# Attention and expert kernel: the scatter behind the next unit's first gathers, biases in small rounds, weight loads in 2 KB descriptors

### What is the reference?

```python
x = x + layernorm(attention(layernorm(x)))      # T 2048, C 1024, 16 heads, causal
z = layernorm(layernorm(x))                     # then an expert block, E = 8, top 2:
mask = sum(one_hot(topi, E) * topv[..., None])  # the two largest softmax weights
w = mask / sum(mask)
hid = gelu(einsum('bth,ehf->btef', z, W1) + b1) # HF 2048
outs = einsum('btef,efh->bteh', hid, W2) + b2
x1 = x; u = layernorm(x1)                       # the expert block's own input
x = x1 + layernorm(u + sum(outs * w[..., None]))
```

### Which lines change?

In GpSimd's order of issue the scatter of unit u-1 moves from ahead of the gathers of b2 and of the next W1 halves to behind them. The biases of the units' experts, before computed in five rounds of eight units ahead of the first result, are computed in ten rounds of four units, one ahead of the first turned tokens and then one per unit; their scratch tile is halved and moved off the third staging tile, so that the SP queue's third load waits for them no longer. The staged weight loads are cut into descriptors of 512 float32 instead of rows of 2048.

```diff
--- before.py
+++ after.py
@@ -257,7 +257,7 @@
         W2s = [vt("W2a", [128, 16384], BF16, 32 * KB), vt("W2b", [128, 16384], BF16, 96 * KB)]
         lst = vt("lst", [128, 16 * NU], F32, 128 * KB)
         yb = [vt("yb%d" % i, [128, 1024], F32, (132 + 4 * i) * KB) for i in range(2)]
-        b1t = vt("b1t", [128, 1024], F32, 140 * KB)
+        b1t = vt("b1t", [128, 512], F32, 184 * KB)
         b2s = [vt("b2a", [128, 1024], F32, 160 * KB), vt("b2b", [128, 1024], F32, 148 * KB)]
         hT = [vt("hT%d" % i, [128, 2048], BF16, (152 + 4 * i) * KB) for i in range(2)]
         zg = [vt("zg%d" % i, [128, 1024], BF16, (164 + 2 * i) * KB) for i in range(4)]
@@ -434,14 +434,12 @@
             for r in range(1, NRUN):
                 for k in range(NPC):
                     n = NPC * (r - 1) + k
-                    if n == 2:
-                        e.wait_ge(s_b1, 5)
                     if n >= 3:
                         e.wait_ge(s_cv, n - 2)
                     src = w1_in if k < 8 else w2_in
                     r0 = r * 256 + (k % 8) // 4 * 128
-                    e.dma_start(out=wst[n % 3][:, :], in_=src[r0:r0 + 128, k % 4 * 2048:k % 4 * 2048 + 2048]
-                                ).then_inc(s_ws[n % 3], 16)
+                    e.dma_start(out=wst[n % 3][:, :], in_=src[r0:r0 + 128, k % 4 * 2048:k % 4 * 2048 + 2048],
+                                max_dma_last_dim=512).then_inc(s_ws[n % 3], 16)
                 if r >= 2:
                     e.wait_ge(s_y, CAP * (r - 1))
                     e.dma_start(out=b2s[r % 2][:, :], in_=bass.AP(tensor=b2_in.tensor, offset=r * C,
@@ -589,13 +587,13 @@
                 same = n if n < NU and n % CAP else None
                 if u + 5 < NU:
                     list_gather(u + 5)
-                if u >= 1:
-                    y_scatter(u - 1)
-                    if u % CAP:
-                        b2_gather(u)
+                if u % CAP:
+                    b2_gather(u)
                 if same:
                     w_gather(same, 0)
                     w_gather(same, 1)
+                if u >= 1:
+                    y_scatter(u - 1)
                 if u + 3 < NU:
                     z_gather(u + 3)
                 if same:
@@ -957,7 +955,7 @@
                 if u == 0:
                     e.wait_ge(s_b1a, 16)
                 else:
-                    e.wait_ge(s_b1, u // 8 + 1)
+                    e.wait_ge(s_b1, u // 4 + 1)
                 b1 = b1p if u else b1a
                 if u >= 2:
                     e.wait_ge(s_m2, 16 * (u - 1))
@@ -1383,23 +1381,29 @@
                     e.wait_ge(s_ws[n % 3], 16 * (n // 3 + 1))
                     e.tensor_copy(dst[:, k % 8 * 2048:k % 8 * 2048 + 2048], wst[n % 3][:, :]).then_inc(s_cv, 1)
 
-            for u in range(4):
+            def biases(k):
+                e.tensor_tensor(ap(b1t, 0, [[128, 4], [8, 16], [1, 8]]), ap(oneh, 32 * k, [[8, 4], [0, 16], [1, 8]]),
+                                ap(b1a, 0, [[0, 4], [1, 16], [16, 8]]), ALU.mult)
+                e.drain()
+                e.reduce_sum(b1p[:, 64 * k:64 * (k + 1)], ap(b1t, 0, [[8, 64], [1, 8]]), axis=AX).then_inc(s_b1, 1)
+                e.drain()
+
+            tokens(0)
+            e.wait_ge(s_b1a, 16)
+            biases(0)
+            for u in range(1, 3):
                 tokens(u)
             turned(0)
+            tokens(3)
             tokens(4)
-            e.wait_ge(s_b1a, 16)
-            for k in range(5):
-                e.tensor_tensor(ap(b1t, 0, [[128, 8], [8, 16], [1, 8]]), ap(oneh, 64 * k, [[8, 8], [0, 16], [1, 8]]),
-                                ap(b1a, 0, [[0, 8], [1, 16], [16, 8]]), ALU.mult)
-                e.drain()
-                e.reduce_sum(b1p[:, 128 * k:128 * (k + 1)], ap(b1t, 0, [[8, 128], [1, 8]]), axis=AX).then_inc(s_b1, 1)
-                e.drain()
             u_stored(e)
             for u in range(NU):
                 r, i = u // CAP, u % CAP
                 casts(u)
                 if u + 1 < NU:
                     turned(u + 1)
+                if u + 1 < NU // 4:
+                    biases(u + 1)
                 e.wait_ge(s_b2r[r % 2], 16 * (r // 2 + 1))
                 if i:
                     e.wait_ge(s_b2g[r % 2], 16 * ((CAP - 1) * (r // 2) + i))
```

### What did one profiled run look like?

How to read it: one execution, slowest core, us unless ns; L and a number is a source line. 1 busy time by engine, 2 the same in 40 slices (tenths; PEclk the granted TensorE clock), 3 DMA queues, 4 the chain that set the end, 5 groups by cost and what they waited for, 6 DMA issues and landing times.

```text
span 1534.3 us, 31321 instructions; the slowest of 8 cores (1477.1 to 1534.3 us)
## 1 busy us (share of the span) xinstructions
PE 1184.1 (77%) x10006; PEld 673.9 (44%) x10099; DVE 739.9 (48%) x1592; ACT 611.4 (40%) x1877; POOL 391.4 (26%) x343
## 2 busy tenths in 40 slices
PE   3799998889989898145787787877888778788820
PEld 1333233222323233134565665655566556566610
DVE  4666766764545555755343344243443434422228
ACT  0346657666687787311222222221222122222227
POOL 2000000000000001234444344354353543433310
PEclk9899999899999999567999899998999999989865
DMA  9904202211434145259858677498574885838267
GB/s 204 152 3 111 76 35 78 77 50 49 95 86 105 50 105 132 98 142 274 253 144 257 179 216 231 145 279 241 171 255 139 274 262 152 262 84 262 29 157 309
DMA packets 76362, 238.64 MB, mean 156 GB/s; under 512 B 29936, under 2 KB 33392, under 8 KB 60656
## 3 DMA queue, kind: packets, MB, share of 16 engines
q1 hardware_dynamic: 36224, 187.70, 36.4%
q0 software_dynamic: 39984, 48.93, 18.4%
HBM read 756.34 MB, written 53.22 MB: 528 GB/s over the span
## 4 chain that ended last, share of the span: by engine, by line
PE 49%; DMA 26%; DVE 8%; issue 6%; ACT 4%; DVEq 4%; POOL 2%; another core or an unknown queue 1%; ACTq 0%; POOLq 0%; SPq 0%
PE pb L820 16%; DMA W1b<-w,idx 11%; DMA W1a<-w,idx 10%; PE pb L631 7%; PE pb L832 6%; PE pb L687 5%; PE pb L714 5%; PE pb L640 3%; PE pb L719 3%; PE pb L650 3%; DMA WV<-wv 2%; DVEq L988 2%; ACT slab L878 2%; DMA b2a<-b2h,idx 1%; ACT hT L969 1%
## 5 line engine op out<-in xcount | busy, mean ns | idle before, releaser
L969 ACT ACTIVATE hT<-pb,b1p 128x128 bf16<-128x128 f32 x624 | 176.6, 370 | 604.5 <-PE pb L820 576.2
L878 ACT ACTIVATE slab<-pb 128x512 bf16<-128x512 f32 (+3 forms) x896 | 315.8, 482 | 184.8 <-PE pb L687 181.3
L522 POOL DMA_INDIRECT tab<-dat,posi x24 | 24.2, 1010 | 486.2 <-DVE posi L1077 482.6
L832 PE MATMUL pb<-W2a,hT 128*128 128x512 bf16 x620 | 137.1, 379 | 2.2 <-DMA W2a<-w,idx 1.2
L832 PE MATMUL pb<-W2b,hT 128*128 128x512 bf16 x620 | 137.1, 379 | 1.5 <-issue 0.5
L820 PE MATMUL pb<-zTa,W1a 128*128 128x128 bf16 x1536 | 106.7, 239 | 37.8 <-DMA W1a<-w,idx 26.6
L714 PE MATMUL pb<-slab,VS 128*64 128x512 bf16 (+3 forms) x640 | 124.5, 375 | 12.9 <-DVE slab L1159 10.8
L571 POOL DMA_INDIRECT accd<-yb,toki x40 | 85.4, 2135 | 181.1 <-DVE yb L1413 118.0
L820 PE MATMUL pb<-zTb,W1b 128*128 128x128 bf16 x1536 | 98.6, 228 | 33.0 <-DMA W1b<-w,idx 20.3
L820 PEld LDWEIGHTS pb<-zTa,W1a 128*128 128x128 bf16 x1536 | 102.9, 108 | 44.6 <-issue 43.7
L719 PE MATMUL pb<-slab,FS 128*64 128x512 bf16 (+3 forms) x640 | 117.2, 354 | 0.0
(11 more groups left out here) (276 smaller groups left out, 1742.5 us busy)
## 6 DMA issues: line engine op xcount, KB each, us to landing
wst<-w SPq DMA_DIRECT2D x112, 1024.0 KB
x1f<-x1d SPq DMA_DIRECT2D x4, 2048.0 KB
accf<-accd SPq DMA_DIRECT2D x8, 1024.0 KB, 15.5
y<-accf SPq DMA_DIRECT2D x16, 512.0 KB, 5.5
xt<-x SPq DMA_DIRECT2D x15, 512.0 KB, 5.0
x1d<-xt SPq DMA_DIRECT2D x14, 512.0 KB, 2.8
accd<-at SPq DMA_DIRECT2D x12, 512.0 KB, 3.9
xr<-x SPq DMA_DIRECT2D x10, 512.0 KB, 5.9
```

What stands on the lines that cost most here:

```text
L832: r = e.matmul(PB[2 * (u % 2) + hs][:, :], hT[u % 2][:, fc * 128:(fc + 1) * 128], W2s[h][:, fc * 1024 + hs * 512:fc * 1024 + hs * 512 + 51 ...
L878: r = e.activation(slab[it % 4][:, hp * 512 + a0:hp * 512 + a1], PB[2 * (it % 2) + hp][:, a0:a1], AF.Exp, bias=float(bias), scale=0.125)
L969: e.activation(hT[u % 2][:, fc * 128:(fc + 1) * 128], PB[bk][:, c0:c0 + 128], AF.Gelu, bias=b1[:, n:n + 1], scale=1.0).then_inc(s_ge, 1)
```

### What were the times without the change?

| | us |
|---|---|
| time, median of 3 (lowest to highest) | 1535.05 (1533.39 to 1565.75) |
| profiled execution, its own time | 1535.88 |
| span of its slowest core (0); others | 1534.3; 1477.1 to 1516.5 |
| TensorE busy, share | 1184.1, 77% |
| VectorE busy, share | 739.9, 48% |
| chain that ended last: TensorE, DMA | 49%, 26% |
| SP queue (q1): packets, MB, share of 16 engines | 36224, 187.70, 36.4% |
| GpSimd queue (q0): the same | 39984, 48.93, 18.4% |
| one run of five units, 886 to 988 us: TensorE busy; granted clock; DMA share | 79.40; 0.92; 0.71 |

### What was predicted before the run?

The prediction took the expert stage to be paced by TensorE, waiting for the first product's weight gathers. From 1535 us it took 50 for those waits and 12 for the stage's start: 1473 us, range 1435 to 1518.

### Did it help?

Run time went down by 4.5%.

| | before | after |
|---|---|---|
| time, us (median, 4 runs each) | 1534.22 | 1459.8 (1453.99 to 1465.72) |
| profiled execution: own time; span of its slowest core | 1535.88; 1534.3 | 1462.02; 1460.5 (core 5) |
| median span of the eight cores | 1500.0* | 1453.5 |

Ratio 0.9552, 95% interval 0.9458 to 0.9645: faster. So the size is 2 to 5% by the slowest core, and the two ratios differ by more than their intervals.

What follows compares the result with a forecast made beforehand.

Steps and rivals of the forecast that it cites:

- What bounds the stage: Expert stage: TensorE sets the pace but waits 117.6 us in all for gathers of the first product's weights.
- The scatter ahead and the SP queue's 8 KB packets make the gather late: GpSimd queue, expert stage: both together explain why TensorE resumes only 14.9 us after the scatter's issue.
- The gather lands in 5 to 9 us: First product's weights: the gather lands that soon after the change, so most of the 14.9 us wait goes.
- The change shortens the SP queue's turns: Staged weight loads: turns of the SP queue go from 8 KB packets to 2 KB, the bytes stay.
- the way by which the kernel might get slower: 2 KB packets cost more engine time, casts and turned tokens come late, W2 gathers wait behind the scatter: 1550 us.
- Of the 117.6 us, 50 come back: TensorE's waits for the first product's gathers: 40 to 45% counted back, 50 us.
- A run of five units can't get under 85 to 90 us: Expert stage: at a DMA share of 0.71 over a 102 us run, engines leave room for about that.
- The start gives 12 us: Stage start: with half-size bias rounds and the load not held, unit 1 starts when unit 0 ends, about 12 us.
- The W2 gathers would wait behind the scatter instead: Second product's gathers: the scatter now stands ahead of them, with about the same slack, so not all 117.6 us returns.
- The sum, 1535 - 50 - 12 = 1473: Whole kernel: 1535 us less 50 for gather waits and 12 for the stage's start gives 1473 us.

Runs made afterwards that it cites:

- the two ratios: The changed kernel against the kernel before, unedited, in two comparisons: 0.9552 at first, 0.9785 later on another chip.

### Why was the prediction right on the time, and wrong on one part?

**The main cause.** The order of GpSimd's queue carries the gain. In the kernel before, the scatter of a 512 KB tile was issued some 5 us ahead of the gather of the next unit's first weights, on the same queue, and TensorE waited 117.6 us in all for such gathers. With the order alone changed these waits fell to 22.1 us (medians of the eight cores: 116.1 to 32.8), a run of five units went from 96.2 to 88.0 us (median of the cores), and the kernel took 0.9666 of the time of before (0.9587 to 0.9746). The small bias rounds save 15 to 17 us in the first run (100.6 to 84.7 us with the loads in rows of 8 KB, 107.7 to 90.5 with short packets of 512 bytes). The short packets alone gave 0.992, and with the new order in place they cost 4 us per run (88.4 to 92.5 with the new biases, 88.0 to 91.8 with the old).

The three parts one after the other, by the median span of the eight cores in one profiled execution each: the order takes 1500.0 to 1440.5 us (59.5 less), the small bias rounds take it on to 1430.2 (10.3 less), and the short packets bring it back to 1453.5 (23.3 more). So the kernel with the order and the bias rounds, and its loads left in rows of 8 KB, was the fastest of all, and by this measure the part meant as help cost a third of the gain.

**Point by point.**

- *What bounds the stage: TensorE, waiting for the first product's gathers.* Right. The 117.6 us went to zero in the changed kernel.
- *The scatter ahead and the SP queue's 8 KB packets make the gather late.* Right on both: taking away either one removes most of the wait. The order alone left 22.1 us, the short packets alone 5.4 us. The Trainium skill, "DMA: Bandwidth & Descriptors", section "Queues, rings and completion order", says that each DMA engine takes turns between the queues that have work, and that a turn is a whole packet, typically some 9 to 17 descriptors. By that rule smaller descriptors on one queue let the other through sooner, and the kernel before with only its loads cut short agrees (117.6 us of W1 waits to 5.4).
- *The gather lands in 5 to 9 us.* Right for the changed kernel, but by the short packets more than by the order. From issue to landing of the W1b gathers, core 5, in us: the kernel before, with the order alone changed, with the packets alone shortened, and the changed kernel.

```profile
DMA to landing us min/median/max: 2.1/11.9/15.4
DMA to landing us min/median/max: 2.1/11.2/14.7
DMA to landing us min/median/max: 2.2/7.2/12.0
DMA to landing us min/median/max: 2.1/7.0/8.5
```

  A little was enough, as TensorE has about 10 us of other work from the issue. In the timelines of all cores, over the 28 units behind the first run whose weights are gathered, the first gather was issued 6.3 us after the product before it began and the next product began 13.3 us after the issue; with the order alone these are 5.6 and 11.0 us (medians). That is 3.0 us a unit, 84 us in 28 units, and the W1 waits fell by 83.3 (116.1 to 32.8).
- *The change shortens the SP queue's turns, and that is part of the gain.* This is the step that failed. The turns were to be 2 KB and were 512 bytes (2048 packets for a load of 1 MB). The short packets were counted as help, with no term of the sum for their price; it stood only as the way by which the kernel might get slower. The runs put the price in every run of units. The same 187.70 MB took 36.4% of 1534.3 us before and 44.8% of 1460.5 us after, that is 558 and 654 us of all 16 engines; with rows of 8 KB and the rest of the change kept it was 39.5% of 1451.4, or 573. The loads come later, VectorE waits 261.0 us for them instead of 153.5, and since it casts before it turns the next tokens, TensorE waits 107.0 us for those (16.4 before). With rows of 8 KB that wait is 4.8 us.
- *Of the 117.6 us, 50 come back.* Too high for the whole change, a little low for the order alone. Medians of the cores: the order alone gave 59.5 us over the whole span, 49 of it in the six runs after the first (8.2 each); with the short packets' 23.3 us taken off, 36 are left for what the prediction put at 50.
- *A run of five units can't get under 85 to 90 us.* The reason given does not give this number: a share of 0.71 over 102 us is 72 us of the DMA engines' time, and the changed kernel ran at a share of 0.95 from 700 to 960 us. The changed kernel stayed above it all the same (92.5); with rows of 8 KB a run takes 88.0 to 88.4.
- *The start gives 12 us.* Right in mechanism, a little small. Unit 1 followed unit 0 by 17.2 instead of 30.6 us, 13.4 us less; the first run gained 15 to 17 us from the biases. With the new order the later runs gave 2 to 4 us of that back, and the span fell by 10.3 us (rows of 8 KB) and 13.7 us (short packets).
- *The W2 gathers would wait behind the scatter instead.* 5.5 us in the changed kernel, but 30.7 us with rows of 8 KB and 37.5 with the order alone. This turn of the wait is real, and it is where the short packets help; it costs less than what they take.
- *The sum, 1535 - 50 - 12 = 1473.* It measured 1459.8, and 1478.17 on another chip. By core medians the change is worth 1500.0 - 1453.5 = 46.5 us: 19.8 in the first run (110.3 to 90.5), 22 in the next six, 5 before and after. So the terms traded: the start gave more than 12, the gathers less than 50, and the prediction had no term for the 23.3 us of the short packets. That the total of 62 us less came near the 74.4 measured is in part luck. The first ratio rests partly on the base: 1534.22 us for the kernel before in this comparison, 1515.36 and 1520.65 in the two later ones; and the slowest core of the profile of before stood 34 us above the median of its eight cores, that of after 7.

**What stays open.** Why the changed kernel took 1459.8 us in one comparison and 1478.17 in the other. The medians over its cores explain 6 us of it (1448.3 and 1454.5 us); the rest is that the slowest core stood 7 to 14 us above the median in the first comparison and 10 to 24 in the other, and why is not known. Also open is whether the casts' loads come late from the engine time of short packets or from how the SP queue issues them: both were seen (see below), and no run parted them. Packets of 2 KB, as the prediction meant them, were not run.

### What carries over to other kernels?

Put on a shared software queue first what the bounding engine waits for next, and behind it what nobody reads soon: a scatter ahead of a gather is paid by whoever needs the gather. Shorter packets on a competing queue buy the same relief at a price in engine time per byte, and where loads feed an engine that works in program order, that price comes out as another wait; so try the order without the shorter packets before both together. Look in the profile's packet counts whether a cut of the loads came out at the size that was meant. Compare stages by the medians of the cores: the slowest core of one profile against that of the other (73.8 us) overstated this change (46.5).

### What did the runs show of the hardware?

- Cutting 8 KB rows to packets of 512 bytes on the SP queue raised the time of its packets by 14 to 17% for the same bytes (573 and 558 us of 16 engines to 654), though only 117 of its 187.70 MB were cut. The Trainium skill, "DMA: Bandwidth & Descriptors", section "Specifications", gives 512 bytes as the least transfer for line rate; in this mix of two queues, packets of just that size still took more engine time for the same bytes than rows of 8 KB, and for this mix the measurement decides.
- A load instruction of 1 MB kept the SP queue for 0.328 us (median) with rows of 8 KB and 3.172 us with packets of 512 bytes, 9.804 us at most, as these rows of the tile wst say, before and after (duration min/median/max in ns, first and last start).

```profile
L443 SPq DMA_DIRECT2D wst<-w x112: 327/328/1490, 652.7 to 1342.8; - x112
```

```profile
L441 SPq DMA_DIRECT2D wst<-w x112: 367/3172/9804, 651.8 to 1284.1; - x112
```

- A gather whose indices are out of bounds still released TensorE only 14.9 us after its issue, with a 512 KB scatter ahead of it on its queue. It moved no weights: GpSimd's queue moved 48.93 MB in all, and 40 scatters (21.0 MB), 40 gathers of tokens (10.5 MB) and the direct weight loads that GpSimd issues (16.8 MB) sum to 48.3, which leaves no room for one weight gather of 2 MB.
